# Transfers split over two queues, a product padded to 128 rows, and a new order of the work on all engines

**Profiler page.** One profiled execution on the slowest core, in us unless ns is written; L12 is line 12 of the kernel. 1 busy time (PEld: TensorE's weight loads), 2 busy tenths in 40 slices (PEclk: granted clock), 3 DMA queues, 4 the chain that ended last, 5 costly groups with the idle time before them and its releaser, 6 DMA issues.

```text
span 74.8 us, 2153 instructions; the slowest of 8 cores (73.0 to 74.8 us)
## 1 busy us (share of the span) xinstructions
PE 69.3 (93%) x778; PEld 59.7 (80%) x778; DVE 59.5 (80%) x192; ACT 49.0 (65%) x130; POOL 41.7 (56%) x66
## 2 busy tenths in 40 slices
PE   2999899998899999999999998999999999989970
PEld 2516779796799989998998886989999997967960
DVE  4964897569998876787599899797999789798750
ACT  2969978999179369999960035685225896883800
POOL 5982915699939948997200043059333049698500
DMA  0359992003124725480000000000000000000422
GB/s 6 92 141 302 334 366 121 0 0 57 16 50 65 91 33 91 73 134 0 0 9 0 9 0 0 0 0 9 0 0 4 0 0 0 9 0 0 140 74 66
DMA packets 12678, 4.29 MB, mean 57 GB/s; under 512 B 10998, under 2 KB 11896, under 8 KB 12668
## 3 DMA queue, kind: packets, MB, share of 16 engines
q1 hardware_dynamic: 12660, 4.15, 22.3%
q10 hardware_dynamic: 8, 0.01, 0.2%
HBM read 3.07 MB, written 0.56 MB: 49 GB/s over the span
## 4 chain that ended last, share of the span: by engine, by line
PE 67%; DVE 16%; ACT 9%; issue 4%; POOL 1%; DVEq 0%; ACTq 0%
PE bank L363 7%; PE bank L420 7%; DVE xn L1021 5%; PE bank L595 4%; PE bank L609 4%; PE bank L597 4%; PE bank L596 4%; PE banks L531 3%; PE bank L464 3%; PE bank L469 3%; PE bank L463 3%; ACT h L801 3%; PE bank L358 3%; PE bank L368 3%; PE bank L519 3%
## 5 line engine op out<-in xcount | busy, mean ns | idle before, releaser
L1403 POOL TENSOR_TENSOR rstd<-mv,mhalf 128x2 f32<-128x2 f32 x12 | 8.6, 718 | 9.3 <-DVE mv L1015 9.1
L420 PE MATMUL bank<-w_wide,h 128*128 128x128 f32 x84 | 12.7, 286 | 0.0
L801 ACT ACTIVATE h<-banks,small_in 128x256 f32<-128x256 f32 x23 | 9.7, 473 | 2.9 <-PE banks L399 2.8
L420 PEld LDWEIGHTS bank<-w_wide,h 128*128 128x128 f32 x84 | 10.8, 192 | 0.2
L363 PE MATMUL bank<-ones_h 128*128 128x256 f16 x43 | 8.9, 363 | 1.3 <-DVE ones_h L1237 1.3
L1412 POOL TENSOR_TENSOR r_z<-z_ss,mhalf 128x2 f32<-128x2 f32 x4 | 2.8, 712 | 12.0 <-ACT sq L856 12.0
L363 PEld LDWEIGHTS bank<-ones_h 128*128 128x128 f16 x43 | 5.3, 130 | 4.3 <-issue 1.5
L1021 DVE TENSOR_SCALAR xn<-xres,mv,rstd 128x128 f32<-128x128 f32 x16 | 6.9, 470 | 1.1 <-POOL rstd L1403 0.9
L595 PE MATMUL bank<-zT_hi,l_hi 128*112 128x256 f16 x24 | 6.6, 276 | 0.0
L398 PE MATMUL banks<-xnT_hi,w 128*128 128x256 f16 x24 | 6.3, 290 | 0.3 <-DVE xnT_lo L1037 0.2
L597 PE MATMUL bank<-zT_hi,l_lo 128*112 128x256 f16 x24 | 6.5, 272 | 0.0
(11 more groups left out here) (168 smaller groups left out, 206.7 us busy)
## 6 DMA issues: line engine op xcount, KB each, us to landing
mlpw<-mlp_w SPq DMA_DIRECT2D x1, 592.0 KB, 8.3
mixw<-mix_w SPq DMA_DIRECT2D x1, 576.0 KB, 7.3
t_mat<-impulse_dram SPq DMA_DIRECT2D x4, 128.0 KB, 4.1
out<-xres SPq DMA_DIRECT2D x3, 128.0 KB, 2.2
xres<-x SPq DMA_DIRECT2D x2, 128.0 KB, 3.7
w_raw<-w1t SPq DMA_DIRECT2D x1, 256.0 KB, 5.3
w_raw<-w2t SPq DMA_DIRECT2D x1, 256.0 KB, 6.4
res_rows<-residue_rows SPq DMA_DIRECT2D x1, 256.0 KB, 6.5
```

Of the source, the lines that this page charges most:

```text
L420: mm = pe.matmul(o, h32[:, n % 2, f, cut], w2_wide[:, f, :], start=False, stop=last and f == fs[-1])
L801: act.activation(h32[:, n % 2, f, :], ps, ACT.Gelu, bias=bias, scale=2.0).then_inc(gelu_done, 1)
L1403: pool.tensor_tensor(rstd[:, which, span(i)], mv[:, which, span(i), 1], mhalf[:, span(i)], ALU.pow)\
```

**Old kernel.**

| | before |
|---|---|
| median of 3 runs | 76.7 us (76.48 to 76.97) |
| the profiled execution | 76.57 us, span of its slowest core 74.8 us (cores 73.0 to 74.8) |
| granted TensorE clock, all cores | 1.0 |
| busy: TensorE / weight loads / VectorE / ScalarE / GpSimd | 69.3 / 59.7 / 59.5 / 49.0 / 41.7 us |
| chain that ended last, by engine | TensorE 67%, VectorE 16%, ScalarE 9%, issue 4%, GpSimd 1% |
| read from and written to HBM | 3.07 MB, 0.56 MB |

**Reference program.**

```python
def _ternary(w):
    scale = jnp.maximum(jnp.mean(jnp.abs(w)), 1e-08)
    return jnp.clip(jnp.round(w / scale), -1.0, 1.0)

def ffn(x, W1, b1, W2, b2):
    h = gelu_exact(x @ _ternary(W1).T + b1)            # 128 -> 512
    return h @ _ternary(W2).T + b2                      # 512 -> 128

def attn(u, ...):                                       # u: 1024 x 128
    z = rmsnorm(u) @ in_proj_w.T                        # 128 -> 384
    z = causal_conv3(z) + short_b                       # per channel, 3 taps
    x2, x1, v = split(z)
    h = sum_s residues[:, s] * exp(log_poles[:, s] * t) # 16 poles a channel
    xv = x1 * v
    y = (causal_conv(xv, h) + xv * D_skip) * x2
    y = y @ out_proj_w.T + u
    zm = rmsnorm(y)
    return y + (gelu_tanh(zm @ l1_w.T) * (zm @ l2_w.T)) @ l3_w.T

x = x + 0.5 * ffn(layernorm(x))
x = x + attn(layernorm(x))
x = x + 0.5 * ffn(layernorm(x))
```

**Modification.** The first quarter of x and all of w2 are loaded through ScalarE's queue, ahead of the poles; SyncE's queue begins with w1, and the residues come after all of x. The poles' buffer and the selecting matrix get 128 rows instead of 4; GpSimd clears both first, and the product reads all 128 rows. On VectorE the two constants swap, with a semaphore step each, and TensorE's total waits for the second. The orders of calls on all four compute engines change: the keep_warm counts, the totals of the weights, the clears of the Toeplitz matrix, the ternary weights, the poles' powers, and, further on, neighbours are swapped. The diff is cut to its core; of the hunks left out, each only moves a call by a place or a few within its engine's list in the later stages.

```diff
@@ -99,8 +99,8 @@
         l3 = mlpw[0:GP, L3_AT:MLP_COLS].rearrange("p (f d) -> p f d", f=NG)
 
 
-        lp_quads, res_rows = sb("lp_quads", [QUADS, C * S]), sb("res_rows", [P, C * S])
-        quad_of = sb("quad_of", [QUADS, P])
+        lp_quads, res_rows = sb("lp_quads", [P, C * S]), sb("res_rows", [P, C * S])
+        quad_of = sb("quad_of", [P, P])
         v_all = sb("v_all", [P, C, S])
         q_all, q_pairs = sb("q_all", [P, NM, C]), sb("q_pairs", [P, NM, C])
         h_cols, h_rows = sb("h_cols", [P, C]), sb("h_rows", [P, C])
@@ -158,6 +158,7 @@
             sem("w1_loaded"), sem("w2_loaded"), sem("small_loaded"), sem("b2_loaded"), sem("poles_loaded"),
             sem("residues_loaded"), sem("mix_loaded"), sem("mlp_loaded"))
         quad_ready, poles_spread, brow_zeroed = sem("quad_ready"), sem("poles_spread"), sem("brow_zeroed")
+        poles_zeroed, quad_zeroed = sem("poles_zeroed"), sem("quad_zeroed")
         (impulse_stored, v_placed, t_placed, q_placed, out_stored) = (
             sem("impulse_stored"), sem("v_placed"), sem("t_placed"), sem("q_placed"), sem("out_stored"))
 
@@ -327,13 +328,11 @@
                 sp.wait_ge(resid_done, NB + i + 1 + tiles.start % T4)
                 sp.dma_start(out[:, tiles, :], xres[:, tiles, :]).then_inc(out_stored, 16)
 
-            sp.dma_start(xres[:, 0:T4, :], x[:, 0:T4, :]).then_inc(x_loaded[0], 16)
+            sp.dma_start(w1s[:], w1t).then_inc(w1_loaded, 16)
             sp.dma_start(sm[:, 0:B2_AT], smalls[:, 0:B2_AT]).then_inc(small_loaded, 16)
-            sp.dma_start(w1s[:], w1t).then_inc(w1_loaded, 16)
             sp.dma_start(xres[:, T4:half, :], x[:, T4:half, :]).then_inc(x_loaded[1], 16)
-            sp.dma_start(w2s[:], w2t).then_inc(w2_loaded, 16)
+            sp.dma_start(xres[:, half:TILES, :], x[:, half:TILES, :]).then_inc(x_loaded[2], 16)
             sp.dma_start(res_rows[:], residue_rows).then_inc(residues_loaded, 16)
-            sp.dma_start(xres[:, half:TILES, :], x[:, half:TILES, :]).then_inc(x_loaded[2], 16)
             sp.dma_start(sm[0:2, B2_AT:SMALL_COLS], smalls[0:2, B2_AT:SMALL_COLS]).then_inc(b2_loaded, 16)
             sp.dma_start(mixw[:], mix_w).then_inc(mix_loaded, 16)
             sp.dma_start(mlpw[:], mlp_w).then_inc(mlp_loaded, 16)
@@ -368,6 +367,7 @@
                 pe.matmul(ps_poles, quad_of[:], lp_quads[:], start=True, stop=True).then_inc(poles_spread, 1)
 
             def total(w):
+                pe.wait_ge(consts, 2)
                 pe.wait_ge(abs_summed, w + 1)
                 pe.matmul(ps_abs[w], ones_f[:], absum[:, w:w + 1], start=True, stop=True).then_inc(abs_total, 1)
 
@@ -610,18 +610,17 @@
                 last.then_inc(l3_mm, 1)
 
             pe.wait_ge(consts, 1)
-            keep_warm(ps_x2, 10)
+            keep_warm(ps_x2, 13)
             spread_poles()
-            keep_warm(ps_x2, 6)
+            keep_warm(ps_x2, 3)
+            total(0)
             ffn_transpose(0)
-            total(0)
-            keep_warm(ps_x2, 10)
+            keep_warm(ps_x2, 8)
             ffn_up(0, 0)
-            keep_warm(ps_x2, 1)
-            ffn_transpose(1)
             total(1)
             ffn_up(0, 1)
-            keep_warm(ps_x2, 4)
+            ffn_transpose(1)
+            keep_warm(ps_x2, 5)
             ffn_up(1, 0)
             ffn_up(1, 1)
             down_first(0, 0)
@@ TensorE's order, further on
...
             down_first(2, 1)
+            mix_transpose(0)
+            down_last(2, 1)
             down_first(3, 0)
-            down_last(2, 1)
-            mix_transpose(0)
...
-            mix_transpose(1)
             v_hi(0)
             v_lo(0)
+            mix_transpose(1)
...
-            keep_warm(ps_x1, 2)
+            keep_warm(ps_x1, 3)
             project_out(0)
+            keep_warm(ps_x1, 1)
             project_out(1)
-            keep_warm(ps_x1, 5)
             project_out(2)
-            project_out(3)
-            keep_warm(ps_x2, 5)
+            keep_warm(ps_x1, 12)
             z_transpose(0)
             z_transpose(1)
+            project_out(3)
             project_out(4)
...
@@ -871,47 +870,50 @@
                     act.wait_ge(glu_done, j - 1)
                 act.activation(g1[:, j % 2, :], ps_l12[j % 3][0:GP, 0, :], ACT.Gelu_apprx_tanh).then_inc(g1_done, 1)
 
-            act.dma_start(lp_quads[:], one_row_a_quad(pole_rows)).then_inc(poles_loaded, 16)
-            act.wait_ge(consts, 1)
+            act.dma_start(xres[:, 0:T4, :], x[:, 0:T4, :]).then_inc(x_loaded[0], 16)
+            act.dma_start(w2s[:], w2t).then_inc(w2_loaded, 16)
+            act.wait_ge(poles_zeroed, 1)
+            act.dma_start(lp_quads[0:QUADS, :], one_row_a_quad(pole_rows)).then_inc(poles_loaded, 16)
+            act.wait_ge(consts, 2)
             clear_taps(0)
+            clear_taps(1)
             warm_table(0, ACT.Exp)
-            clear_taps(1)
             decays()
-            clear_taps(2)
-            clear_taps(3)
+            weight_sum(0)
             v_powers()
+            ffn_split_hi(0)
             q_powers()
-            weight_sum(0)
-            ffn_split_hi(0)
-            warm_table(1, ACT.Gelu)
             weight_sum(1)
-            clear_taps(4)
+            warm_table(3, ACT.Gelu)
             ffn_gelu(0, 0)
             ffn_split_hi(1)
             ffn_gelu(0, 1)
             ffn_gelu(0, 2)
             ffn_gelu(0, 3)
-            clear_taps(5)
+            clear_taps(2)
+            clear_taps(3)
+            clear_taps(4)
             ffn_gelu(1, 0)
+            ffn_split_hi(2)
             ffn_gelu(1, 1)
             ffn_gelu(1, 2)
-            ffn_split_hi(2)
             ffn_gelu(1, 3)
-            clear_taps(6)
-            clear_taps(7)
+            clear_taps(5)
             ffn_gelu(2, 0)
             ffn_gelu(2, 1)
+            ffn_split_hi(3)
             ffn_gelu(2, 2)
-            ffn_split_hi(3)
+            clear_taps(6)
             ffn_gelu(2, 3)
             ffn_gelu(3, 0)
             ffn_gelu(3, 1)
             ffn_gelu(3, 2)
             ffn_gelu(3, 3)
+            clear_taps(7)
+            mix_split_hi(0)
             warm_table(2, ACT.Gelu_apprx_tanh)
-            mix_split_hi(0)
+            copy_v(0)
             mix_split_hi(1)
-            copy_v(0)
             mix_norm(2)
             mix_norm(3)
             copy_v(1)
@@ -1230,11 +1232,12 @@
 
             def select_quads():
                 dve.wait_ge(ident_ready, 1)
-                dve.tensor_copy(quad_of[:, :].rearrange("q (a c) -> q a c", a=QUADS),
+                dve.wait_ge(quad_zeroed, 1)
+                dve.tensor_copy(quad_of[0:QUADS, :].rearrange("q (a c) -> q a c", a=QUADS),
                                 ident[0:QUADS, 0:QUADS].unsqueeze(2).to_broadcast([QUADS, QUADS, C])).then_inc(quad_ready, 1)
 
-            dve.memset(ones_f[:], 1.0)
             dve.memset(ones_h[:], 0.5).then_inc(consts, 1)
+            dve.memset(ones_f[:], 1.0).then_inc(consts, 1)
             dve.memset(xinT_hi[:, 0:K - 1], 0.0)
             dve.memset(xinT_lo[:, 0:K - 1], 0.0).then_inc(halo_ready, 1)
             dve.memset(x2_raw[:, 0:K - 1], 0.0)
@@ -1243,39 +1246,39 @@
             for which, eps in ((FFN1, LN_EPS), (MIX, MIX_EPS), (FFN2, LN_EPS)):
                 dve.memset(bn[:, which, :, STAT:STAT + 2], 0.0)
                 dve.memset(bn[:, which, :, STAT + 2:STAT + 3], D * eps)
+            dve.memset(v_mat[:], 0.0).then_inc(v_zeroed, 1)
             select_quads()
-            dve.memset(v_mat[:], 0.0).then_inc(v_zeroed, 1)
             row_stats(FFN1, 0)
             aggregate(FFN1, 0)
             spread_decays()
             ffn_norm(0)
             signs(0)
+            threshold(0)
+            ternary_w1(0)
             row_stats(FFN1, 1)
+            ternary_w1(1)
             aggregate(FFN1, 1)
-            threshold(0)
             ffn_split_lo(0)
-            ternary_w1(0)
+            signs(1)
             ffn_norm(1)
-            ternary_w1(1)
-            signs(1)
+            threshold(1)
+            ffn_split_lo(1)
+            ternary_w2()
             row_stats(FFN1, 2)
             aggregate(FFN1, 2)
             row_stats(FFN1, 3)
-            threshold(1)
-            ffn_split_lo(1)
-            ternary_w2()
             aggregate(FFN1, 3)
             ffn_norm(2)
+            ffn_norm(3)
             ffn_split_lo(2)
-            ffn_norm(3)
             ffn_residual(0)
             row_stats(MIX, 0)
-            aggregate(MIX, 0)
             sum_states()
             impulse_rows()
             impulse_skip()
+            impulse_high()
+            aggregate(MIX, 0)
             ffn_split_lo(3)
-            impulse_high()
             impulse_low()
             ffn_residual(1)
             row_stats(MIX, 1)
@@ -1513,6 +1516,8 @@
                 pool.tensor_tensor(h_lo[:, n % 2, f, :], h32[:, n % 2, f, :], h_hi[:, n % 2, f, :], ALU.subtract)\
                     .then_inc(pool_split if f == 0 else third_ready, 1)
 
```

(98 more changed lines are left out.)

**Predicted.** It took the first 20 us to be bound by a chain over several engines from w1's arrival to the up products, later nearly all TensorE; 1.0 us off for the whole front, swaps nothing: 76.7 - 1.0 = 75.7 us, range 74.7 to 77.0.

**Outcome.** The kernel now needs 4.2% more time.

| | before | after |
|---|---|---|
| median | 76.59 us (76.34 to 76.97, 4 runs) | 79.89 us (79.27 to 80.33, 4 runs) |
| the profiled execution | 76.57 us, slowest core's span 74.8 us | 79.79 us, slowest core's span 78.0 us (cores 75.7 to 78.0) |
| busy: TensorE / weight loads / VectorE / ScalarE / GpSimd | 69.3 / 59.7 / 59.5 / 49.0 / 41.7 us | 68.1 / 59.2 / 60.3 / 48.9 / 42.2 us |

The change made the kernel slower by 4.2% (ratio 1.0421, 95% interval 1.0336 to 1.0505), about 3.3 us, where 1.0 us less was forecast. Medians here count every execution, ratios only those in the chip's faster state, so the two can differ a little. The busy times hardly moved: what was added is waiting.

A forecast was written before the change was run, and what follows sets the result against it.

The forecast's parts named there:

- w1 lands 0.9 us sooner: At the kernel's start: w1 is issued at about 0.7 us instead of 1.63, so it should land some 0.9 us sooner.
- the total of w1's absolute values comes 0.5 us sooner: TensorE's total of w1 in the front: put at 7.2 us, 0.5 us sooner.
- The first up product, put at 9.9 us: End of the front chain: starts only some 0.3 us sooner, as both ternary halves now precede VectorE's low split.
- the way to the other side: Front: poles land after 6 us behind w2, total slips to 8.7, three clears delay gelus; kernel about 77.4 us.
- w1 arrives, ScalarE sums it: First 20 us before the change: w1's arrival, with its sum starting at 6.93 us, begins the chain that bounds the kernel.
- VectorE's run up to the low split shortens: VectorE up to the low split at 20.05 us: its run shortens, within 1.0 us for the whole front.
- The fourth pair's norm: Moves ahead of the low split; took 1.76 us beside GpSimd and should fall to 0.6.
- the quick pace of TensorE: Up products 210 ns apart until 12.2 us, then 110 ns; if the padded poles product brings this earlier, a few tenths return.
- the swaps behind 42 us: Swaps around 42 to 46 us, where warm products grow from 12 to 16 (110 ns each): come to nothing.
- The three clears that ScalarE keeps: Between the gelus of the first and second pair of tiles: 0.6 us each, eating part of the gain.
- the second half of w1 would be ready sooner: Up products of w1's second half, at 12.02 us before: about 1.3 us sooner.

**Why the prediction was wrong.**

**The main cause** is the transfers moved to ScalarE's queue: with the old queues put back alone, the changed kernel took 77.42 us instead of 79.89, and the transfers alone took the kernel before to 79.05 us. w2 (256 KB) was not used until 9.5 us before, and stood behind x, the small inputs, w1 and the second piece of x in one queue. On a second queue it is fetched at the same time as these. With only w2 on the second queue, w1 landed at 6.5 to 7.8 us; with all but the poles on one queue it was there at 4.7 to 6.5 us in the new order and at 5.4 to 6.9 in the kernel before. With the full change x's first statistics began at 4.06 to 6.69 us over the cores (3.89 before), the small inputs were used at 6.35 us on the profiled core (3.76), and the poles at 5.43 to 7.27 us (3.59). The clock is not the cause: in the profiled execution of the changed kernel seven of eight cores, the slowest among them, kept a granted clock of 1.00. The kernel's time is that of its slowest core. The Trainium skill (Trainium Kernel Development and Optimization, Key Constraints) says that transfers issued by different engines run on the same 16 DMA engines and interleave, and that issuing from several saves only issue time; the landings agree, w1's at 6.5 to 7.8 us beside w2 above all.

**The step that failed first: w1 lands 0.9 us sooner, and the total of w1's absolute values comes 0.5 us sooner.** The prediction priced the queues by their issue times, 0.7 us against 1.63 for w1, and put the total at 7.2 us, with the poles in time for it. w1 did land early, at 4.8 us on the profiled core, but ScalarE has the decays ahead of its sum, and these waited for the small inputs, issued behind w1, until 6.35 us: w1 was summed at 6.47 us, 0.5 us sooner than before (6.93). And the poles, 8 KB behind 384 KB, took 5.2 us from issue, TensorE stood 2.87 us for them, and the total's product came at 9.48 us on the profiled core. The first up product, put at 9.9 us, ran at 11.93. The late poles were named as the way to the other side, with the total at 8.7 us and the kernel at 77.4 us; the slip was there and larger, and that price held neither the late x and small inputs nor the order's loss.

**w1's landing was not what the kernel before waited for.** The prediction read that kernel's front as "w1 arrives, ScalarE sums it", since on one core w1 landed at 6.93 us, just as the sum began. But on the other seven cores it had landed by 5.4 to 6.6 us, and on all eight the sum began at 6.87 to 6.93 us, when ScalarE was through with the poles' powers. The chain of that kernel that ended last:

```profile
3.63 2.04 PE bank L368 x2
...
5.77 0.69 ACT v_all L777
6.45 0.52 ACT q_all L772
6.97 0.69 ACT size L783 x2
...
7.71 0.59 PE bank L372 x2
8.29 2.16 PE bank L363 x10
```

It goes from the poles' product over their powers (v_all, q_all) to the sum (size) and the total, and then through ten warming products (L363) to the first up product. With the old order and the transfers moved alone, the poles' product began 2.6 us later and the sum 2.5 us later with it (9.44 us). w1's landing became the wait only in the new order with the old queues, where the sum stands ahead of the powers and began at 6.51 us, when w1 was there.

**x and the small inputs were not priced at all.** The prediction looked at w1 and the poles only. With the poles between x and w2 on ScalarE's queue the total ran at 6.64 us, earlier than any of the estimates, and the kernel still took 79.01 us: only 0.9 us came back. With the poles first and x behind them, x's statistics began at 8.20 us and the kernel took 81.88 us.

**"VectorE's run up to the low split shortens" was the wrong way round.** The fourth pair's norm was indeed moved ahead, and it did get shorter (the norms of the third and fourth pair took 1.65 us together, where the fourth's alone had taken 1.76). But with the old queues the first up product was 0.5 us ahead (9.75 us) and the low split of the fourth pair, at 20.96 us, 1.0 us behind the kernel before (19.97): the order itself lost 1.5 us between the two. The statistics of the third pair stood behind the ternary w2, their root on GpSimd came at 13.9 us instead of 11.6, and GpSimd's following work, the product of powers and residues that VectorE sums ahead of the low split, came late as well. With these three calls put back as well the low split ran at 19.53 us and the kernel took 76.64 us (ratio 1.0048 to the kernel before, 1.0004 to 1.0091, where it was 1.0124 without them). The cast of the impulse (0.68 us), which followed the low split before, stands ahead of it in both kernels with the new order; whether it makes the 0.5% that are left was not tested. The prediction looked at the call that moved up and not at those that moved down.

**The padding.** The prediction hoped that a poles' product over all 128 rows would bring the quick pace of TensorE (256 columns in 0.11 us instead of 0.21) earlier. Alone on the kernel before, the padding came with that pace at the first up product on four cores of eight (two before), which does not show that it brings it; the other four, which set the time, paid for the poles' product at 4.21 us instead of 3.59: 77.18 us, 0.8 us more. In the new order with the old queues all eight cores had the quick pace at the first up product, and on the profiled core it began inside the poles' product, which took 1.54 us from 4.06 us, against 2.07 before. There 13 warming products run into the padded one without a pause; whether the padding or the missing pause does this was not separated. Of the 0.5 us gained up to the first up product, 0.4 us are there at the sum of w1 (6.51 us instead of 6.93), ahead of which the pace has no part.

**What held.** The forecast that the swaps behind 42 us come to nothing: from the first product behind the fourth pair's low split to the end it was 54.4 us before and after. The three clears that ScalarE keeps did hold the second pair's gelus back as feared (14.54 us against 14.01, with the old queues), but with them in place and the three calls of VectorE put back the loss was only the 0.5% above. That the second half of w1 would be ready sooner held with the old queues: its first up product ran at 10.34 us instead of 12.02. Sum on the profiled cores: first up product +1.7 us (the transfers +2.2, the new order -0.5), from there to the low split +1.5 us, later 0; 3.2 us, which is the measured difference of the spans (78.0 - 74.8).

**What to carry to other kernels.**

A transfer moved to another engine's queue leaves its place behind the urgent ones: list what every early wait needs, and on a second queue put only what may compete with all of that from the first microsecond. Price a queue by bytes that are in flight together and not by issue times, and look at every core, as the slowest one is the metric. When calls are reordered, follow the ones that moved down to their readers on the other engines.

**What the runs showed of the hardware.**

- Landings scatter between cores, and more so once two queues compete. With x first on the one main queue it landed at 3.1 to 3.5 us over the eight cores; with x on the second queue its first statistics, which waited for it, began between 4.06 and 6.69 us. w1, third on the main queue, scattered before as well: 5.4 to 6.9 us.
- An earlier quick pace can be lost again. With the poles first in ScalarE's queue TensorE stood from 6.9 to 11.4 us, and the granted clock fell to 0.50 (1.2 GHz) near 10 us; it was back between 16 and 18 us. With the poles between x and w2, core 5 stood from 4.0 to 5.4 us and again from 6.9 to 8.5 us, and its clock fell to 0.50 between 7.2 and 7.4 us. With the old queues TensorE stood from 5.9 to 7.4 us and the clock stayed at 1.00. The Trainium skill (TensorE: Matmul & The Clock Gate, Why this matters for your kernels) warns of idle gaps between bursts of products, and the two falls agree in kind.
- At the start the granted clock's record does not tell the level: it read 1.00 from the first microsecond in the kernel before, while products of 256 columns were 0.21 us apart (1.2 GHz) until 12.2 us and 0.11 us apart (2.4 GHz) behind it. The pace of the products tells it.
- A small VectorE copy of 4 x 128 elements ended only behind GpSimd's clear of a large buffer beside it. With the padding alone the clear ran from 2.13 to 3.93 us and the copy from 2.22 to 4.15; in the new order with the old queues, beside the same clear, the copy began at 3.53 us and ended at 4.00. Started 1.3 us sooner, it ended no sooner; that it waits for the clear is read from these ends and was not tested apart.
